# Which engine issues the expert stages' transfers: stores, weight pieces and token rows from ScalarE, transposes alone from SyncE

**Profile.** The page is one execution under the profiler, slowest core; times in us unless marked ns, Lnnn a source line. Parts: engine busy times, 40 slices in busy tenths (PEclk is TensorE's granted clock), DMA queues, the critical chain, the costliest instruction groups (busy, mean ns, idle before and its releaser), DMA issues. The chain is left out here.

```text
span 1234.3 us, 29884 instructions
## 1 busy us (share of the span) xinstructions
PE 1056.1 (86%) x8055; PEld 808.2 (65%) x8056; DVE 744.4 (60%) x2369; ACT 570.7 (46%) x1309; POOL 449.7 (36%) x549
## 2 busy tenths in 40 slices
PE   3899999999999962999999989976878888279996
PEld 2677777777777741777777767755766767246664
DVE  5467777777777764344444433334788887446664
ACT  3457666666666630354444444422444444123332
POOL 3445665666665532000000000005577774312222
PEclk9799999999999975999999999986999999589999
DMA  4113211122211213344444443224643331434441
GB/s 134 32 43 103 81 62 57 59 87 75 70 56 45 71 48 94 87 120 119 117 117 116 118 115 86 82 74 124 242 140 115 115 117 56 120 83 111 112 115 52
DMA packets 153537, 116.25 MB, mean 94 GB/s; under 512 B 87696, under 2 KB 141250, under 8 KB 153219
## 3 DMA queue, kind: packets, MB, share of 16 engines
q1 hardware_dynamic: 141746, 84.51, 24.3%
q0 software_dynamic: 10576, 29.41, 6.8%
q10 hardware_dynamic: 1152, 1.58, 0.5%
HBM read 51.82 MB, written 45.92 MB: 79 GB/s over the span
## 5 line engine op out<-in xcount | busy, mean ns | idle before, releaser
L1468 PE MATMUL e_first<-w_high,e_z_cols 128*128 x824 | 175.2, 315 | 27.3 <-DMA e_z_cols<-z_rows 25.1
L1554 DVE SCALAR_TENSOR_TENSOR e_hidden<-e_first,e_act_out 128x352 f32<-128x352 f32 x103 | 54.0, 524 | 142.3 <-ACT e_act_out L1500 142.3
L1188 PE MATMUL a_out<-a_v_ones,a_probs 128*128 128x65 f32 x1024 | 138.6, 279 | 0.0
L1188 PEld LDWEIGHTS a_out<-a_v_ones,a_probs 128*128 128x128 f32 x1024 | 125.0, 193 | 14.6 <-issue 14.6
L1468 PEld LDWEIGHTS e_first<-w_high,e_z_cols 128*128 128x128 f16 x824 | 80.6, 98 | 74.1 <-issue 39.0
L1671 POOL IOTA a_first_numbers<- 128x2 int32 x1 | 0.1, 125 | 354.0 <-POOLq L70 354.0
L521 POOL DMA_INDIRECT z_rows<-r_z_halves,r_slot_idx x96 | 96.3, 1003 | 65.6 <-issue 33.8
L1559 DVE TENSOR_TENSOR e_hidden_low<-e_hidden_cols,e_hidden_high 128x384 f16<-128x384 f32 (+1 forms) x142 | 84.2, 593 | 49.7 <-ACT e_hidden_high L1509 48.4
L830 ACT ACTIVATE a_probs<-a_scores,a_latent_bias,a_k_scales 128x256 f32<-128x256 f32 x128 | 65.4, 561 | 96.5 <-PE a_scores L1174 62.0
L1500 ACT ACTIVATE e_act_out<-e_first 128x352 f32<-128x352 f32 x103 | 47.8, 464 | 113.5 <-PE e_first L1468 112.8
L1468 PE MATMUL e_first<-w_low,e_z_cols 128*128 x412 | 95.7, 314 | 0.0
(11 more groups left out here) (334 smaller groups left out, 2839.4 us busy)
## 6 DMA issues: line engine op xcount, KB each, us to landing
y_rows<-e_y_rows SPq DMA_DIRECT2D x103, 128.0 KB, 1.8
w_stage<-in_v SPq DMA_DIRECT2D x64, 128.0 KB, 2.1
w_stage_first<-in_w SPq DMA_DIRECT2D x18, 352.0 KB
a_ctx_in<-in_ctx SPq DMA_DIRECT2D x32, 192.0 KB, 3.0
e_token_rows<-z_rows SPq DMA_DIRECT2D x39, 129.0 KB, 2.1
residual<-in_x SPq DMA_DIRECT2D x16, 256.0 KB, 2.8
z_rows<-r_z_halves SPq DMA_DIRECT2D x16, 256.0 KB
a_y_shared<-y_rows SPq DMA_DIRECT2D x16, 256.0 KB, 2.8
```

What stands on the lines that cost most here:

```text
L1188: ins = pe.matmul(O[t][:, h * (D + 1):(h + 1) * (D + 1)], pm[x][:, jt, t * P:(t + 1) * P], va[p][:, jt, h, :], start=i + x == 0, stop=i + ...
L1468: ins = pe.matmul(GU[p][f][:, 0:F], x[z][:, k, :], w[:, ds(off, F)], start=(k == 0 and x is xh and w is wh), stop=(k == KC - 1 and x is xl))
L1554: v.scalar_tensor_tensor(hs[p][:], GU[p][1][:, 0:F], 1.0 / WSCALE, act_out[:], ALU.mult, ALU.mult).then_inc(hidden_done, 1)
```

**Starting point.**

| | us |
|---|---|
| median of 3 runs | 1235.11 (1234.46 to 1237.45) |
| the profiled execution, its own time | 1235.97 |
| its span, first to last instruction | 1234.3 |
| PE busy | 1056.1 (86%) |
| DVE busy | 744.4 (60%) |
| ACT busy | 570.7 (46%) |
| POOL busy | 449.7 (36%) |

**Task.**

```python
x = x + tanh(g_xattn[0]) * _L0_xattn_ref(ctx_768, _layernorm(x), mask, ...)
x = x + tanh(g_ffn[0])   * _L0_ffn_ref(_layernorm(x), ...)      # 8 experts, 2 per token, and a shared one
x = x + tanh(g_xattn[1]) * _L1_xattn_ref(_layernorm(x), ctx_768, ctx_768, ...)
x = x + tanh(g_ffn[1])   * _L1_ffn_ref(_layernorm(x), ...)      # 8 experts, 1 per token
```

```python
# layer 0: h = silu(x W1^T) * (x W2^T), width 352;  o = h W3^T, weighted over the chosen experts
# layer 1: h = gelu(x W1 + b1), width 512;          o = (h W2 + b2) * score
```

**Change tried.** Three kinds of transfers leave SP's stream in the expert phases and stand at the start of ACT's step, ahead of its silu or gelu:

- The store of result rows: SP did it in step s for tile s-2, ACT does it in step s for tile s-3.
- The load of a weight piece: same step, same wait for `low_done`.
- The token rows of layer 1: SP loaded tile s+1 in step s, ACT loads tile s, with its table read.

SP keeps the table read and the transpose of tile s+3, and at the end the wait for the last stores. Each transfer that ACT issues has an increment of `carried_a` ahead of it. Nothing else changes: the same transfers, bytes, buffers and arithmetic.

```diff
-    def load(self, sp, i, q):
+    def load(self, eng, i, q):
         if not isinstance(i, int) or i >= 4:
-            sp.wait_ge(self.low_done, i - 2)
+            eng.wait_ge(self.low_done, i - 2)
+            eng.sem_inc(self.g["carried_a"], 1)
...
-        sp.dma_start(self.stage[q][:], rows).then_inc(self.landed[q], 16)
+        eng.dma_start(self.stage[q][:], rows).then_inc(self.landed[q], 16)
...
                         sp.dma_start_transpose(zT[p][:], zd[ds(r, P), 0:C].bitcast(F16)).then_inc(landed[p], 16)
-                    i, p = s + 1, (q + 1) % NZ
-                    if within(i, tiles) and layer == 1:
-                        r = sp.value_load(g["tabrow"][0:1, ds(i, 1)], min_val=0, max_val=rows - P)
-                        sp.wait_ge(y_out, count(i - NZ + 1))
-                        sp.dma_start(tokens[p][:], zd[ds(r, P), TOKEN:W1]).then_inc(tokens_landed[p], 16)
-                    i, p = s - 2, (q + 2) % 2
-                    if within(i, tiles) and layer == 0:
-                        sp.wait_ge(y_out, i + 1)
-                        sp.dma_start(yd[ds(i * P, P), :], ys[p][:]).then_inc(stored[p], 16)
-                    if next_piece(s, AHEAD, filling):
-                        next_weights.load(sp, s - FIRST + AHEAD, (q + AHEAD) % 4)
...
             @block.scalar
             def _(act):
                 def step(s, q, filling):
+                    i, p = s - 3, (q + 1) % 2
+                    if within(i, tiles) and layer == 0:
+                        act.wait_ge(y_out, i + 1)
+                        act.sem_inc(g["carried_a"], 1)
+                        act.dma_start(yd[ds(i * P, P), :], ys[p][:]).then_inc(stored[p], 16)
+                    if next_piece(s, AHEAD, filling):
+                        next_weights.load(act, s - FIRST + AHEAD, (q + AHEAD) % 4)
+                    i, p = s, q % NZ
+                    if within(i, tiles) and layer == 1:
+                        r = act.value_load(g["tabrow"][0:1, ds(i, 1)], min_val=0, max_val=rows - P)
+                        act.wait_ge(y_out, count(i - NZ + 1))
+                        act.sem_inc(g["carried_a"], 1)
+                        act.dma_start(tokens[p][:], zd[ds(r, P), TOKEN:W1]).then_inc(tokens_landed[p], 16)
                     i, p = s, q % 2
```

**Effect.** Change in run time: -1.1%.

The change makes the kernel faster: 1223.51 us median (1221.22 to 1228.26) against 1235.17, ratio 0.9887 with a 95% interval of 0.9845 to 0.9928. A second measurement of the same kernel gave 1223.28 us and 0.9877 (0.9835 to 0.9918). Forecast were 1222.2 us and a range of 1217 to 1240, with 60% on the case that came.

The account below looks back on a forecast made before the run. SP's instruction stream was taken to bound layer 0's steps with weight pieces. From the profiled 1235.97 us, 12.9 us off gives 1223.1; the median, 0.86 us below that execution, gives 1222.2 us, range 1217 to 1240.

Parts of the forecast that it names:

- the case that came: The prediction's own forecast: faster, 1222.2 us, with its own range 1219 to 1227; chance 60%.
- SP's stream of instructions is the bound: Layer 0 steps with weight pieces: SP's issuing and register work, 3.40 us on average, exceeds TensorE's 3.105 us per tile.
- 3.40 on average: Layer 0's middle stretch: us per tile, from silus 48 tiles and 163.23 us apart.
- 14.2 - 1.3 = 12.9 us in layer 0: Gain in layer 0: 14.2 us excess over TensorE's pace, less 1.3 us that stay, if ACT can carry the rest.
- TensorE's waits called "issue": Way out of layer 0's hardware loop: waits of 1.05 and 0.24 us, taken for code fetching, expected to stay.
- ACT's new step: Layer 0 step with a piece: store covered by DVE's low half, load follows, silu 0.2 us late, regained within each step.
- the 0.1 to 0.3 that I named as a sign: Sign of being right: ACT's silus with pieces start 0.1 to 0.3 us later behind TensorE's first product than without.
- by up to 1.5 us before TensorE sees it: Layer 0: DVE ends the low half at +1.54 and TensorE needs it at +3.1, so ACT may be 1.5 us late.
- Rival 1: Layer 0: ACT becomes the bound if issues cost half a microsecond more, step 3.25 us, total 1230 us; chance 12%.
- Rival 2: Layer 0: ACT's transfers wait for SP's transposes, 3.5 us per tile in 64 steps, total 1248 us; chance 20%.
- Rival 3: Nothing changes, 1235 us: data movement is the limit, or layer 1 gives back layer 0's gain; chance 8%.
- Layer 1: DVE, ACT and DVE set the pace with no transfer in it; gain 0, with 1 us either way.

Follow-up runs that it names:

- a dose of 0.57 us on SP: A second table read per transpose on SP in layer 0: on the kernel before, 1282.92 us, ratio 1.0406; on the changed kernel, 1222.77 us, ratio 0.9898.
- the dose on ACT: Changed kernel with one table read added on ACT ahead of each silu in layer 0: 1240.37 us, ratio 1.004 to the kernel before.
- the kernel that makes them overlap: Changed kernel with ACT's store and weight piece load put behind the silu, not ahead of it: 1224.94 us, ratio 0.992 to the kernel before.
- the last two kernels: Layer 1's high half put ahead of the gelu: on the changed kernel, 1204.28 us; on the kernel before, with all transfers on SP, 1223.66 us.

**Why the prediction was right.**

**The bound.** "SP's stream of instructions is the bound" in the steps with pieces: shown. SP had no wait there and now waits in each step. Either transfer taken away frees TensorE, and a dose of 0.57 us on SP costs 0.60 us per step before and nothing after. The "3.40 on average" was read with the way out of the loop in it: up to silu 74 the tiles came every 3.35 us, as SP's transposes did, and the next two took 9.1 us together.

**The size.** Forecast were 14.2 - 1.3 = 12.9 us in layer 0; measured 13.4. Tiles 28 to 76 went from 163.2 us to 149.7 (first and last silu of that stretch, 48 tiles), against the 149.0 of TensorE's own pace. So 0.6 us stayed where I left 1.3 for TensorE's waits called "issue". There are still two such waits at the way out, of 0.4 and 0.3 us where they were 1.05 and 0.24; that code has to be fetched there was my guess, and no run tests it. The tiles before and behind that stretch took 0.1 us more each, which makes 13.4 of 13.6. So the forecast for layer 0 came within half a microsecond by a mechanism that holds and one term that was too large. The median fell by 11.7 us and in the second measurement by 12.5; that these are not 13.4 is within what the attention phases move by themselves.

**ACT's new step.** I had the store's issue from +1.95 to +2.35 and the load's from +2.90 to +3.25, behind the silu. Counted from the transpose's start at 642.98, which is where TensorE's first product ends, they are at +1.91 to +2.25 and at +2.80 to +3.16, and the silu follows at +3.28 (forecast about +3.3). By the medians it is 0.18 + 0.08 = 0.26 us later than without a piece, inside the 0.1 to 0.3 that I named as a sign. The result rows keep their place with 0.30 us of idle time ahead of them, where I had 0.3. The issue costs 345 and 361 ns at the median, by the 348 that I took from another place. **That ACT may be late "by up to 1.5 us before TensorE sees it"** holds for a single step only and is easily misread: a lateness that comes again in each step adds up, and a dose of 0.63 us showed at once.

**Rival 1** gave 0.36 us per step as free, and the dose on ACT says 0.34. It did not come, for the issues cost no more on ACT than on SP. It is the rival that was closest: more than a third of a microsecond on top per step, and the gain would have begun to shrink.

**Rival 2** (the queues exclude each other) is refuted by the kernel that makes them overlap. I gave it 20% for want of a row with a transpose beside an issue of ACT; no such row was in the trace of before.

**Rival 3** fell with the first profile. The Trainium skill's sentence that issue time "is usually small relative to the DMA itself" (DMA: Bandwidth & Descriptors, "Issuing engines are not separate DMA queues") does not carry over to this stream. One store's issue of 0.41 us is small against the 1.8 us until it lands. But SP's next issue follows 0.27 us behind it without waiting for the landing, so that only the issues add up: 1.97 us of issuing and 1.28 of register work and table read filled a step of 3.25 us. Here the measurement decides.

**Layer 1** was forecast at 0 and moved by less than 0.1 us. The reason given, that no transfer is in its pace, holds only while that pace is slower than SP's 3.4 us per step, as the last two kernels show.

**What to carry to other kernels.**

An engine that only issues transfers has no busy time on the page. Add up its issues, registers and table reads per step and look at its own waits. If it has none, and the engine that it feeds waits for its transfers, it is the bound; buffers can hide this for the first dozen steps and more. No waits alone do not show it: in layer 1 here its stream was full as well, and lightening it brought nothing. Take away just enough to give it waits again; once it has them, each further transfer moved brings nothing and fills the stream of an engine that computes, where 0.63 us more per step cost the whole gain. A move that is worth nothing now can be worth something behind the next edit, so try it again after one.

**What was not expected of the hardware.**

The issues of the transposes on SP took 1191 ns at the median where other transfers no longer stood between them, and 1210 before. Issues on ACT inside such a transpose took 0.36 us at the median and at most 0.46: almost no contention for the issue, while the landings came 0.3 to 0.4 us later. In the written-out steps just ahead of the first loop one load on ACT took 0.86 us (0.88 in the second profile), and one store on SP had taken 1.18 us before; why is not shown. And the attention phases, with the same code, differ by more than what was measured here: the first silu started between 488.3 and 503.5 us, the latest of them in the profile where the granted clock was 0.68 from 50 to 100 us.
